# Recurrent layers: VectorE's operations for the two chunks of a slot joined into single ones of 1024 columns

## The diff under test

In a slot's time part the steps of VectorE are one instruction for both chunks, each with one signal that counts two, in place of two instructions; so are the two mixes for the receptance. The scan for the running maximum stays one for each chunk, and so do the norms, the differences, both mixes for the keys and all steps after the numerator's addition. All eight PSUM banks lie in two tensors of four banks, so that an instruction can read two neighbouring banks. Waits that were for one chunk are now for the later chunk of the two.

```diff
@@ -174,7 +174,8 @@
         def by_seq(ap):
             return ap.rearrange("p (b t) -> p b t", t=SEQ)
 
-        banks = [ctx.enter_context(nc.psum_tensor(f"bank{k}", [P, CH], F32)) for k in range(8)]
+        lower, upper = (ctx.enter_context(nc.psum_tensor(f"banks_{n}", [P, G * CH], F32)) for n in ("lower", "upper"))
+        banks = [half[:, CH * k:CH * k + CH] for half in (lower, upper) for k in range(G)]
 
         def A(g):
             return banks[g][:, :]
@@ -489,6 +490,26 @@
             square_scalar(act, i, f"tm{tn}", coming)
             rstd_scalar(act, i, f"tm{tn}", coming)
 
+        def chunks2(ap, n):
+            return ap.rearrange("p (c b t) -> p c b t", c=2, t=n)
+
+        def padded2(name, two):
+            return per[name][:, two[0] * CHP:(two[0] + 2) * CHP]
+
+        def seqs2(name, two, shift=0):
+            return chunks2(padded2(name, two), PAD)[:, :, :, 1 - shift:PAD - shift]
+
+        def flat2(name, two):
+            v = padded2(name, two).rearrange("p (c n) -> p c n", c=2)[:, :, 0:CH]
+            return v.rearrange("p c (b t) -> p c b t", t=SEQ)
+
+        def upper2(two):
+            return chunks2(upper[:, two[0] * CH:(two[0] + 2) * CH], SEQ)
+
+        def mix2(dst, l, name, two):
+            return nc.vector.scalar_tensor_tensor(flat2(dst, two), flat2("sq", two), par(l, name),
+                                                  seqs2("hp", two, 1), ALU.mult, ALU.add)
+
         def par(l, name):
             return lwt[l % 2][:, LP[name]:LP[name] + 1]
 
@@ -533,51 +554,46 @@
             norm_vector(dve, i, f"cm{cl}", par(cl, "ln2"), channels)
             diff(dve, i, f"cm{cl}", channels)
             mix_channel("cmix_k", "m0", ck_mixed)
-            mix_time(dve, i, tl, times, "mix_v", "m1", v_mixed)
             if times:
+                last = per_layer(i, tl, times[-1])
+                mix2("m1", tl, "mix_v", times).then_inc(v_mixed, 2)
                 dve.wait_ge(wdec_done, i * LAYERS + (tl + 1))
-            for g in times:
-                dve.wait_ge(k_copied, per_layer(i, tl, g))
-                nc.vector.tensor_tensor_scan(padded("mx", g), wdec[tl % 2][:, :], padded("kp", g), NEG,
-                                             ALU.add, ALU.max).then_inc(mx_done, 1)
-            for g in times:
-                dve.wait_ge(mx_done, per_layer(i, tl, g))
-                nc.vector.scalar_tensor_tensor(by_seq(flat("E", g)), seqs("kp", g), decay, seqs("mx", g, 1),
-                                               ALU.add, ALU.subtract).then_inc(rise_done, 1)
-            if times == (0, 1):
-                dve.wait_ge(bonus_decay, i * LAYERS + (tl + 1))
-            for g in times:
-                dve.wait_ge(rise_done, per_layer(i, tl, g))
-                nc.vector.tensor_scalar(seqs("e2", g), by_seq(flat("E", g)), 0.0, None, ALU.min).then_inc(e2_arg, 1)
-                nc.vector.tensor_scalar(seqs("e1", g), by_seq(flat("E", g)), 0.0, None, ALU.max).then_inc(e1_arg, 1)
-                nc.vector.tensor_scalar(flat("E", g), flat("E", g), wbonus[:, tl % 2:tl % 2 + 1], CLAMP,
-                                        ALU.add, ALU.min).then_inc(bonus_arg, 1)
-            mix_channel("cmix_r", "m1", cr_mixed)
-            mix_time(dve, i, tl, times, "mix_r", "m2", r_mixed)
-            for g in times:
-                dve.wait_ge(values, per_layer(i, tl, g))
-                dve.wait_ge(e2_done, per_layer(i, tl, g))
-                nc.vector.tensor_tensor(ev_seqs(g), seqs("e2", g), by_seq(B(g)), ALU.mult).then_inc(ev_done, 1)
-            for g in times:
-                dve.wait_ge(e1_done, per_layer(i, tl, g))
-                nc.vector.tensor_tensor_scan(padded("de", g), padded("e1", g), padded("e2", g), 0.0,
-                                             ALU.mult, ALU.add).then_inc(den_done, 1)
-            for g in times:
-                dve.wait_ge(bonus_done, per_layer(i, tl, g))
-                dve.wait_ge(den_done, per_layer(i, tl, g))
-                nc.vector.tensor_tensor(by_seq(flat("m1", g)), by_seq(flat("E", g)), seqs("de", g, 1),
-                                        ALU.add).then_inc(dn_done, 1)
-            for g in times:
-                dve.wait_ge(ev_done, per_layer(i, tl, g))
-                nc.vector.tensor_tensor_scan(padded("nu", g), padded("e1", g), padded("vs", g), 0.0,
-                                             ALU.mult, ALU.add).then_inc(num_done, 1)
-            for g in times:
-                nc.vector.tensor_tensor(flat("m0", g), flat("E", g), B(g), ALU.mult).then_inc(bv_done, 1)
-            for g in times:
-                dve.wait_ge(bv_done, per_layer(i, tl, g))
-                dve.wait_ge(num_done, per_layer(i, tl, g))
-                nc.vector.tensor_tensor(by_seq(flat("m0", g)), by_seq(flat("m0", g)), seqs("nu", g, 1),
-                                        ALU.add).then_inc(nn_done, 1)
+                for g in times:
+                    dve.wait_ge(k_copied, per_layer(i, tl, g))
+                    nc.vector.tensor_tensor_scan(padded("mx", g), wdec[tl % 2][:, :], padded("kp", g), NEG,
+                                                 ALU.add, ALU.max).then_inc(mx_done, 1)
+                dve.wait_ge(mx_done, last)
+                nc.vector.scalar_tensor_tensor(flat2("E", times), seqs2("kp", times), decay, seqs2("mx", times, 1),
+                                               ALU.add, ALU.subtract).then_inc(rise_done, 2)
+                if times == (0, 1):
+                    dve.wait_ge(bonus_decay, i * LAYERS + (tl + 1))
+                dve.wait_ge(rise_done, last)
+                nc.vector.tensor_scalar(seqs2("e2", times), flat2("E", times), 0.0, None, ALU.min).then_inc(e2_arg, 2)
+                nc.vector.tensor_scalar(seqs2("e1", times), flat2("E", times), 0.0, None, ALU.max).then_inc(e1_arg, 2)
+                nc.vector.tensor_scalar(flat2("E", times), flat2("E", times), wbonus[:, tl % 2:tl % 2 + 1], CLAMP,
+                                        ALU.add, ALU.min).then_inc(bonus_arg, 2)
+            if channels:
+                mix2("m1", cl, "cmix_r", channels).then_inc(cr_mixed, 2)
+            if times:
+                mix2("m2", tl, "mix_r", times).then_inc(r_mixed, 2)
+                dve.wait_ge(values, last)
+                dve.wait_ge(e2_done, last)
+                nc.vector.tensor_tensor(seqs2("vs", times), seqs2("e2", times), upper2(times), ALU.mult).then_inc(ev_done, 2)
+                dve.wait_ge(e1_done, last)
+                nc.vector.tensor_tensor_scan(padded2("de", times), padded2("e1", times), padded2("e2", times), 0.0,
+                                             ALU.mult, ALU.add).then_inc(den_done, 2)
+                dve.wait_ge(bonus_done, last)
+                dve.wait_ge(den_done, last)
+                nc.vector.tensor_tensor(flat2("m1", times), flat2("E", times), seqs2("de", times, 1),
+                                        ALU.add).then_inc(dn_done, 2)
+                dve.wait_ge(ev_done, last)
+                nc.vector.tensor_tensor_scan(padded2("nu", times), padded2("e1", times), padded2("vs", times), 0.0,
+                                             ALU.mult, ALU.add).then_inc(num_done, 2)
+                nc.vector.tensor_tensor(flat2("m0", times), flat2("E", times), upper2(times), ALU.mult).then_inc(bv_done, 2)
+                dve.wait_ge(bv_done, last)
+                dve.wait_ge(num_done, last)
+                nc.vector.tensor_tensor(flat2("m0", times), flat2("m0", times), seqs2("nu", times, 1),
+                                        ALU.add).then_inc(nn_done, 2)
             for g in channels:
                 dve.wait_ge(ffn_out, per_layer(i, cl, g))
                 dve.wait_ge(rr_gate, per_layer(i, cl, g))
```

## The program it belongs to

```python
for l in range(n_layer):                      # 4 layers
    h = layer_norm(x, ln1_w[l]);  prev = time_shift(h)
    k = (h * mix_k + prev * (1 - mix_k)) @ Wk.T
    v = (h * mix_v + prev * (1 - mix_v)) @ Wv.T
    r = sigmoid((h * mix_r + prev * (1 - mix_r)) @ Wr.T)
    # scan: per step, with w = -exp(time_decay), u = time_first
    #   out = (e1 * num + e2 * vt) / (e1 * den + e2)   with the exponents capped by max(mx, kt + u)
    #   num, den, mx are carried on with max(mx + w, kt)
    wkv = wkv_scan(k, v, time_decay[l], time_first[l])
    x = x + (r * wkv) @ Wo.T
    h = layer_norm(x, ln2_w[l]);  prev = time_shift(h)
    kk = (h * cmix_k + prev * (1 - cmix_k)) @ Ck.T          # 128 -> 512
    vv = square(relu(kk)) @ Cv.T                            # 512 -> 128
    rr = sigmoid((h * cmix_r + prev * (1 - cmix_r)) @ Cr.T)
    x = x + rr * vv
```

## Baseline

| | |
|---|---|
| time, median of 3 runs | 2053.62 us (2049.35 to 2053.72) |
| time of the profiled execution | 2046.35 us |
| its span | 2044.5 us |
| TensorE matmul busy | 1706.8 us (83%) |
| VectorE busy | 1277.2 us (62%), 2069 instructions |
| ScalarE busy | 1158.8 us (57%) |
| chain that ended last | PE 50%, DVE 23%, issue 13%, ACT 10%, POOL 3% |

### Its profile

How to read it: one execution, slowest core, us unless ns; L and a number is a source line. 1 busy time by engine, 2 the same in 40 slices (tenths; PEclk the granted TensorE clock), 3 DMA queues, 4 the chain that set the end, 5 groups by cost and what they waited for, 6 DMA issues and landing times.

```text
span 2044.5 us, 26164 instructions
## 1 busy us (share of the span) xinstructions
PE 1706.8 (83%) x9096; PEld 802.1 (39%) x9096; DVE 1277.2 (62%) x2069; ACT 1158.8 (57%) x1934; POOL 160.2 (8%) x116
## 2 busy tenths in 40 slices
PE   3888887876999977788888786999997787968888
PEld 1333332344555532233333254555542354323532
DVE  5898894795344445889885596444436495227922
ACT  3777775355677753677766355577763454144522
POOL 0000000560000000000000372000000020001100
PEclk8999998897999997899998899899997998789969
DMA  3000000000000002000000000000000100020000
GB/s 140 1 17 15 3 1 0 1 2 1 1 1 1 1 31 86 1 17 0 17 1 0 0 2 2 1 1 1 1 21 26 56 2 1 0 83 1 2 0 21
DMA packets 9201, 28.67 MB, mean 14 GB/s; under 512 B 1008, under 2 KB 1136, under 8 KB 8432
## 3 DMA queue, kind: packets, MB, share of 16 engines
q1 hardware_dynamic: 9072, 26.95, 3.6%
HBM read 20.66 MB, written 6.29 MB: 13 GB/s over the span
## 4 chain that ended last, share of the span: by engine, by line
PE 50%; DVE 23%; issue 13%; ACT 10%; POOL 3%; DMA 1%; DVEq 0%; ACTq 0%; POOLq 0%; SPq 0%
PE bank L1006 7%; PE bank L281 6%; PE bank L276 5%; PE bank L882 5%; PE bank L375 4%; DVE b_m L496 3%; PE bank L884 3%; PE bank L883 3%; PE bank L1358 2%; PE bank L1356 2%; DVE b_de L840 2%; PE bank L1366 2%; PE bank L1022 2%; DVE b_mx L541 2%; ACT b_rs L291 2%
## 5 line engine op out<-in xcount | busy, mean ns | idle before, releaser
L375 PE MATMUL bank<-b_m,layer_weights 128*128 128x512 f32 x576 | 293.5, 649 | 76.0 <-DVE b_m L496 62.9
L276 PE MATMUL bank<-x,wts 128*128 128x512 f32 x288 | 164.7, 701 | 75.9 <-DVE x L587 26.6
L375 PEld LDWEIGHTS bank<-b_m,layer_weights 128*128 128x128 f32 x576 | 114.7, 205 | 244.7 <-DVE b_m L496 108.2
L1076 ACT ACTIVATE b_vs<-bank,b_de 128x512 f32<-128x512 f32 x256 | 159.0, 685 | 85.3 <-PE bank L884 85.3
L286 ACT ACTIVATE b_sq<-bank 128x512 f32<-128x512 f32 x144 | 83.3, 595 | 199.6 <-PE bank L276 199.5
L281 PE MATMUL bank<-b_sq,wts 128*128 128x512 f32 x288 | 148.8, 641 | 22.8 <-ACT b_sq L286 22.8
L1006 PE MATMUL bank<-b_vs,b_m 128*64 128x512 f32 x512 | 142.3, 632 | 0.0
L291 ACT ACTIVATE b_rs<-bank,wts 128x512 f32<-128x512 f32 x144 | 98.9, 687 | 52.3 <-PE bank L281 52.3
L276 PEld LDWEIGHTS bank<-x,wts 128*128 128x128 f32 x288 | 57.5, 216 | 168.6 <-issue 41.4
L496 DVE SCALAR_TENSOR_TENSOR b_m<-b_sq,layer_weights,b_hp 128x512 f32<-128x512 f32 x160 | 110.2, 750 | 0.0
L281 PEld LDWEIGHTS bank<-b_sq,wts 128*128 128x128 f32 x288 | 50.4, 203 | 120.6 <-ACT b_sq L286 107.1
(11 more groups left out here) (259 smaller groups left out, 3660.1 us busy)
## 6 DMA issues: line engine op xcount, KB each, us to landing
layer_weights<-layer_w SPq DMA_DIRECT2D x8, 836.5 KB, 5.6
context<-ctxT SPq DMA_DIRECT2D x4, 1024.0 KB, 9.9
wts<-w SPq DMA_DIRECT2D x1, 2921.5 KB, 9.6
x_in<-xT SPq DMA_DIRECT2D x8, 256.0 KB, 7.0
kept<-x_in SPq DMA_DIRECT2D x8, 256.0 KB, 2.2
residual<-x SPq DMA_DIRECT2D x8, 256.0 KB, 2.2
x<-residual SPq DMA_DIRECT2D x8, 256.0 KB, 3.5
x_in<-kept SPq DMA_DIRECT2D x8, 256.0 KB, 6.1
```

Source lines behind the costliest of these rows:

```text
L276: nc.tensor.matmul(A(g), W("center"), x_(g), start=True, stop=True).then_inc(centered, 1)
L375: return nc.tensor.matmul(out, lwt[l % 2][:, LW[name]:LW[name] + P], rhs, start=start, stop=stop)
L1076: nc.scalar.activation(h_(n), banks[4 + n % 3][:, :], ACT.Gelu, scale=stat("dinv", p)[:, k:k + 1]).then_inc(gelu_done, 1)
```

## Measured

The edit hardly moved the run time (+0.32%).

The changed kernel takes 2055.76 us (median of 17 runs, 2051.85 to 2063.45), the kernel before on the same chips 2048.43 us (17 runs, 2045.71 to 2061.98). The ratio is 1.0032, 95% interval 1.0018 to 1.0046: slower by 0.32%, about 6.6 us. The prediction was 2053 us with no change that can be measured.

What follows compares the result with a forecast made beforehand. The prediction took VectorE up to the denominator's addition for the second chunk to bound each slot. Starting 0.43 us earlier but releasing the second logarithm 0.05 us later gave +0.8 us over 16 slots: 2053 us, range 2044 to 2061.

Steps and rivals of the forecast that it cites:

- the joins gain and lose alike: Over 16 slots, earlier start and later end of the denominator's addition cancel: +0.8 us in all; within 0.2%, chance 0.5.
- this term: Denominator's joined addition ends for both chunks after 1.22 us, then two logarithms 0.53 us apart: 0.48 us lost a slot.
- What bounds a slot: VectorE runs without gaps up to the denominator's addition, ScalarE idles 2.20 us for it; VectorE's later steps are hidden.
- What a join saves: Ahead of the denominator's addition: 0.06 us per join, 0.13 us for a mix or the exponent's rise; 0.82 us a slot.
- What a handoff costs: On VectorE ahead of the denominator's addition: a dependent operation starts 0.13 us later, three times a slot, 0.39 us.
- the sum: Per slot: 0.82 us saved, 0.39 us added, addition 0.43 us earlier, but second logarithm 0.05 us later.
- The rival that was named: Three small exponent operations lose their faster rate: 26 us, 2079 us, slower by 1.2%; any slowing over 0.2% had chance 0.25.

## Afterwards

### Why the prediction was wrong

It said that the joins gain and lose alike, 0.05 us a slot, and that the time most likely stays within 0.2%; the kernel became slower by 0.32% (0.18 to 0.46%). Two steps failed: the price of a handoff between two operations of VectorE was taken too low, and TensorE's clock was left out.

**The main cause** is the joined addition of the denominator, whose one signal comes only when both chunks are done. ScalarE sits idle waiting for exactly that signal, then does two logarithms in series, where the first had run beside the second half of the addition. From the start of the addition to ScalarE's next ReLU it was 1.84 us and became 2.31 us. That is 0.47 us in each of 16 slots, 7.5 us, against 0.24 us a slot that the other joins gain on the way to the addition. With that join alone put into the kernel before, it took 1.0045 of its time (1.0026 to 1.0063); with that join alone taken out of the changed kernel, 0.9995 of the time before (0.9983 to 1.0007). The prediction had this term right, at 0.48 us; its miss lies in what it set against it. The times alone do not rank the joins, as the kernel before with only the exponent's rise joined took 1.0032 of its time (1.0019 to 1.0046); the periods do, 0.69 us longer with the addition joined and 0.22 us with the rise. The changed kernel without the join of the rise was not run.

**What bounds a slot** was read rightly: VectorE up to that addition, and its later steps hidden. In the changed kernel ScalarE still waits 2.02 us for the addition. The reading came from one slot, though. In half of the slots of the kernel before, ScalarE's idle time there was 0.5 us and not 2.20 us, which leaves less room for a gain.

**What a join saves** was right for the mixes (0.13 us each: two receptance mixes took 2.65 us and take 2.39 us) and a little too small for the three small operations on the exponents, 0.26 us measured for 0.18 us.

**What a handoff costs is the term that was mis-sized.** The prediction took 0.04 us from the end of an operation to the start of one that needs it, from one pair of 512 columns ahead of the recurrent layers; in the slots it is 0.10, 0.14 and 0.13 us, behind the maximum's scan, the rise and the denominator's scan. So three handoffs cost 0.64 us a slot against back-to-back operations, where the sum had 0.39 us. Whether the length or the kind of the operations makes the difference was not tested. With the larger saving on the small operations set against it, VectorE comes to the addition 0.24 us earlier and not 0.43 us. With the 0.47 us lost behind it, a slot is 0.23 us longer, not 0.05 us: 3.7 us in 16 slots. The trace of the kernel before with the rise alone joined shows 0.11 us on either side of it, and its short period is 36.68 us where it was 36.46 us. The Trainium skill, "VectorE: DVE Perf Modes", section "Rules for kernel authors", advises to "Minimize op *count*, not sems"; the trace agrees for the engine's own time, with 208 instructions less and 12.5 us less busy time. For the time of the kernel this case goes against it: it became slower, as the joined operations gave their results later.

**What the sum left out is TensorE's clock.** The 3.7 us of the slots are only about half of the 6.6 us. A slot's period, from the first logarithm of one slot to that of the next, was either 36.46 or about 38.07 us in the kernel before. The long ones are those in which the granted clock falls to its lower level at the norm that opens the next slot, where the first matmuls took 3.62 us for 1.99 us. Seven of twelve periods were of the long kind after the change, six before, in the one profiled execution of each; with only the rise joined it was nine. With two extra matmuls ahead of that norm in both kernels no period was long, all were 36.47 us and 36.69 us, and the medians were 2039.67 and 2041.33 us, 1.7 us apart in place of 7.3 us. The Trainium skill says in "TensorE: Matmul & The Clock Gate", Part 1, that a gate sets the array's clock by how busy the engine has been recently; the extra matmuls, after which the granted clock was 1.00 in a stretch that had 0.57 to 0.63, agree. Each of the three ratios of these kernels to the kernel before has an interval of 2 to 3 us to either side, so how much of the loss is the clock's is known only roughly.

Why a given norm has a fall was not settled. In the kernel before, the six norms behind 2.76 us of idle time had one and the six behind 1.68 us had none; in the changed kernel it was six of seven behind 2.76 us and one of five behind less. But with only the denominator's addition joined, six norms behind 2.76 us had none.

**Where a gain on VectorE would have gone** belongs to this. With only the value mix, the receptance mixes and the values' product joined in the kernel before, the long periods became 0.45 us shorter, as costed, but most of the short ones only 0.15 us, since there ScalarE, itself late from TensorE's slow stretch in the middle of the slot before, no longer waits for VectorE. The kernel took 0.9986 of the time before (0.9969 to 1.0004), not the 0.9965 that the sum gave.

**The rival that was named**, small operations losing their faster rate in the long strided form, did not come: the two clamps took 0.69 us for 1024 columns and 0.43 us for 512, the third operation 0.75 and 0.49 us.

The time of 2055.76 us lies inside the range of 2044 to 2061 us; the claim of no change did not hold. That 2053 us is so near is in part luck: it was worked out from a time before of 2053.62 us, the median of three runs, and over 17 runs that time was 2048.43 us.

### What to carry to other kernels

Before two chunks' operations are joined, look at who waits for the first one's signal: where another engine sits idle for it, the join delays that engine by a good part of the joined operation (0.47 us here, of 1.23 us), while it saves one fixed part (0.06 to 0.13 us). Alternating two chunks hides the handoff between operations that need each other; a joined chain shows each one, so join only steps with something independent between them. In a kernel whose TensorE clock falls in some cycles of its work, compare cycle lengths of the same kind, and try whether the fall can be moved or filled: two matmuls in idle time in each of 14 slots were worth 0.4% here, more than the whole change cost.

### What the runs showed of the hardware

- A dependent operation on VectorE started 0.10 to 0.14 us behind the end of a 1024-column operation or a scan of 520 or 1040 columns in the slots, where one pair ahead of them had shown 0.04 us behind an operation of 512 columns. An independent one starts about 0.09 us before the end of the one ahead: the two products of 0.69 us took 1.28 us together, and the scan behind them started 1.19 us after the first.
- Reading two neighbouring PSUM banks in one operation costs nothing extra: the product of the values took 1.21 us for 1024 columns, the addition without PSUM 1.23 us.
- Seven pairs of extra matmuls in each half (28 in all, 1.88 us for a pair at the upper clock, of results that nobody uses) made the kernel before 8 us faster, 0.9959 (0.9946 to 0.9972).
- In the twelve periods of the kernel before, every slot behind one whose middle had a fall of TensorE's clock had 1.68 us of idle time ahead of the next norm and no fall there; the others had 2.76 us and a fall.
